# Folding the squares of the late groups on VectorE before TensorE sums them

**Profile.** How to read it: one execution, slowest core, us unless ns; L and a number is a source line. 1 busy time by engine, 2 the same in 40 slices (tenths; PEclk the granted TensorE clock), 3 DMA queues, 4 the chain that set the end, 5 groups by cost and what they waited for, 6 DMA issues and landing times.

```text
span 2796.7 us, 41962 instructions; the slowest of 8 cores (2779.6 to 2796.7 us)
## 1 busy us (share of the span) xinstructions
PE 2672.9 (96%) x13055; PEld 1190.7 (43%) x13055; DVE 1552.8 (56%) x2220; ACT 1416.3 (51%) x1570; POOL 126.5 (5%) x245
## 2 busy tenths in 40 slices
PE   3999999997899999999999999999999999999999
PEld 2444444442343443434343444343444454544444
DVE  6676667756888877776877676632112233312111
ACT  6443333434799999999999999920000122100000
POOL 0000000000000000000000001000100000011000
PEclk9999999999999999999999999999999999999999
DMA  9977767656030303122130204358787779398832
GB/s 271 151 117 125 123 119 121 121 93 106 16 61 16 61 19 58 37 42 50 40 58 19 46 16 63 59 103 188 147 169 157 163 180 225 95 170 176 180 92 68
DMA packets 77957, 288.22 MB, mean 103 GB/s; under 512 B 8848, under 2 KB 8976, under 8 KB 62768
## 3 DMA queue, kind: packets, MB, share of 16 engines
q0 software_dynamic: 33616, 176.24, 38.4%
q1 hardware_dynamic: 39520, 92.52, 11.1%
q10 hardware_dynamic: 4608, 16.78, 2.0%
HBM read 426.02 MB, written 33.62 MB: 164 GB/s over the span
## 4 chain that ended last, share of the span: by engine, by line
PE 76%; DMA 8%; DVE 6%; issue 5%; ACT 4%; DVEq 0%; ACTq 0%; SPq 0%; POOL 0%; POOLq 0%
PE big L669 26%; PE big L504 14%; PE bank L600 13%; PE big L586 12%; DMA xres<-xown 4%; ACT uring L778 3%; PE bank L555 2%; PE big L481 2%; PE big L483 2%; DMA qr<-xown 2%; DMA xres<-x2scr 1%; PE bank L546 1%; DVE kwork L980 1%; PE big L608 1%; PE bank L442 1%
## 5 line engine op out<-in xcount | busy, mean ns | idle before, releaser
L778 ACT ACTIVATE uring<-big,shift 128x1024 bf16<-128x1024 f32 (+1 forms) x1056 | 1086.1, 1125 | 88.7 <-PE big L586 72.0
L586 PE MATMUL big<-qr,KV 128*128 128x512 bf16 x2080 | 624.0, 382 | 20.6 <-ACT uring L778 10.9
L600 PE MATMUL bank<-uring,KV 128*128 128x512 bf16 x2080 | 606.8, 381 | 24.0 <-DVE praw L1020 23.1
L669 PE MATMUL big<-xnT,qr 128*128 128x512 bf16 x2816 | 622.8, 381 | 7.0 <-DVE xsum L1151 6.9
L504 PE MATMUL big<-xnT,wq 128*128 128x512 bf16 x2048 | 454.5, 380 | 6.7 <-DVE xnT L873 5.3
L669 PEld LDWEIGHTS big<-xnT,qr 128*128 128x128 bf16 x2816 | 276.0, 98 | 340.2 <-issue 16.7
L1151 DVE TENSOR_TENSOR xsum<-big,xres 128x512 f32<-128x512 f32 x128 | 88.5, 692 | 529.7 <-DMA xres<-xown 226.1
L586 PEld LDWEIGHTS big<-qr,KV 128*128 128x128 bf16 x2080 | 187.0, 98 | 317.9 <-issue 144.3
L600 PEld LDWEIGHTS bank<-uring,KV 128*128 128x128 bf16 x2080 | 201.9, 98 | 281.0 <-issue 46.9
L504 PEld LDWEIGHTS big<-xnT,wq 128*128 128x128 bf16 x2048 | 199.8, 98 | 246.9 <-issue 13.7
L980 DVE TENSOR_TENSOR kwork<-kwork,uring 128x2048 bf16<-128x2048 bf16 x204 | 249.6, 1224 | 65.8 <-ACT uring L778 63.2
(11 more groups left out here) (138 smaller groups left out, 1779.4 us busy)
## 6 DMA issues: line engine op xcount, KB each, us to landing
wq<-wqh POOLq DMA_DIRECT2D x32, 1024.0 KB, 11.0
xnT<-xt POOLq DMA_DIRECT2D x32, 1024.0 KB, 9.4
xnT<-woh POOLq DMA_DIRECT2D x48, 512.0 KB, 25.0
xnT<-wbh POOLq DMA_DIRECT2D x40, 512.0 KB, 26.0
qr<-xown SPq DMA_DIRECT2D x8, 2048.0 KB, 21.9
qr<-xt POOLq DMA_DIRECT2D x16, 1024.0 KB, 7.9
xe<-xt POOLq DMA_DIRECT2D x16, 1024.0 KB, 9.9
xres<-xown SPq DMA_DIRECT2D x64, 256.0 KB, 10.1
```

What stands on the lines that cost most here:

```text
L586: ins = t.matmul(to, key_tile(j), qr[:, 4096 + e * 512:4096 + (e + 1) * 512], start=True, stop=j < e)
L600: ins = t.matmul(ppv, value_tile(j), u_t(b, 1, i), start=(j == 0), stop=(j == e))
L669: ins = t.matmul(yps[n % NB], raw3[:, tt, c * 128:(c + 1) * 128], ws[s % 3][:, c * 512:(c + 1) * 512], start=(c == 0), stop=(c == 31 and s ...
L778: s.activation(u_t(b, len(tiles)), big[BUF["scores", b]][:, 0:n], AF.Exp, bias=shift[:], scale=SCALE).then_inc(a_exp, 1)
```

**Old kernel.**

- time, median of 3 (lowest to highest): 2801.55 us (2800.83 to 2802.55)
- profiled execution: its time, its span: 2798.28 us, 2796.7 us
- spans of the 8 cores: 2779.6 to 2796.7 us
- TensorE matmul busy: 2672.9 us (96%)
- VectorE busy: 1552.8 us (56%)
- ScalarE busy: 1416.3 us (51%)
- GpSimd busy: 126.5 us (5%)
- chain that ended last, by engine: TensorE 76%, DMA 8%, VectorE 6%, issue 5%, ScalarE 4%

**Reference program.**

```python
def _layernorm(x, axis=-1, eps=1e-5):
    m = jnp.mean(x, axis=axis, keepdims=True)
    v = jnp.var(x, axis=axis, keepdims=True)
    return (x - m) / jnp.sqrt(v + eps)

# x: (1, 8192, 4096); 32 heads of 128; one key head and one value head for all
x = x + attn(_layernorm(x))      # q = x@wq, k = x@wk, v = x@wv, causal softmax, @wo
x = x + ffn(_layernorm(x))       # x@W_base.T + b_base + top-2 of 8 low-rank experts
```

**Change tried.** Behind the squaring VectorE adds the second half of the 2,048 columns to the first, and then the second half of those 1,024 to the first, in place. TensorE then sums one tile of 512 columns per part in place of four; parts 0, 2, 4, 6 and parts 1, 3, 5, 7 go to the two strips of PSUM that the even and odd chunks had. The sums of x stay as they are. A new semaphore, `d_sf`, orders the three VectorE operations.

```diff
                         x = xs[:, (c % 8) * 512:(c % 8 + 1) * 512]
                         t.matmul(st[32 * h:32 * h + 32, :], ones[:, 0:32], x,
                                  start=(c < 2), stop=(c >= 30))
-                        ins = t.matmul(st[64 + 32 * h:96 + 32 * h, :], ones[:, 0:32],
-                                       sq[:, (c % 4) * 512:(c % 4 + 1) * 512],
-                                       start=(c < 2), stop=(c >= 30))
-                    ins.then_inc(p_sq, 1)
+                    h = part % 2
+                    t.matmul(st[64 + 32 * h:96 + 32 * h, :], ones[:, 0:32], sq[:, 0:512],
+                             start=(part < 2), stop=(part >= 6)).then_inc(p_sq, 1)
...
                     x = xs[:, (part % 2) * 2048:(part % 2 + 1) * 2048]
-                    v.tensor_tensor(sq, x, x, OP.mult).then_inc(d_sq, 1)
+                    n = 8 * (g - NEARLY) + part
+                    v.tensor_tensor(sq, x, x, OP.mult).then_inc(d_sf, 1)
+                    v.wait_ge(d_sf, 2 * n + 1)
+                    v.tensor_tensor(sq[:, 0:1024], sq[:, 0:1024], sq[:, 1024:2048], OP.add).then_inc(d_sf, 1)
+                    v.wait_ge(d_sf, 2 * n + 2)
+                    v.tensor_tensor(sq[:, 0:512], sq[:, 0:512], sq[:, 512:1024], OP.add).then_inc(d_sq, 1)
```

More of the change, by code:

```diff
@@ L373, in build_nc @@
             c_xl = [sem(f"c_xl{i}") for i in range(NL)]
+            d_sf = sem("d_sf")
             d_sq, p_sq, p_eq, p_vq = sem("d_sq"), sem("p_sq"), sem("p_eq"), sem("p_vq")
```

**Estimate beforehand.** ScalarE was taken to pace the kernel, TensorE close behind. Per stretch, 11.4 us added against 4.5 free put VectorE 7 to 9 us behind; five ticks swallow part, leaving 1 to 4. Eight stretches: likeliest 21 us, 2822 us, range 2802 to 2848.

**After the run.** Run time went up by 3.2%.

The kernel with the change takes 2887.91 us (median of 4, 2886.53 to 2890.17) against 2801.19 us before: a ratio of 1.0319, 95% interval 1.0307 to 1.0332. It is slower by 86.7 us; 2822 us was forecast, with a range that ended at 2848. A ratio is to the kernel before, timed beside the kernel in question.

What follows compares the result with a forecast made beforehand.

Steps and rivals of the forecast that it cites:

- TensorE gains almost nothing: TensorE's 32-column sums already run side by side in two rounds; two rounds would remain after the change.
- the engine that paces these ticks: Between about 670 and 1635 us: ScalarE, one exponential of 1.13 us per tick, with TensorE close behind.
- 11.4 us per stretch: VectorE's added time over a stretch's eight parts: 1.12 us of additions and 0.30 of gaps per part.
- the loss in the right place: In the stretches of squares; VectorE catching up in the 96 us behind each gives lost ScalarE ticks no time back.
- 4.5 us of a stretch are free: In a stretch of squares VectorE is busy 31.54 of 36 us, so 4.5 us could take additions.
- The window from which it read the 4.5 us: A 36 us stretch of squares: VectorE busy 31.54 us, ScalarE 34.41, TensorE 34.54.
- the five ticks between the squares and their sum: Five ticks of 1.13 us, 5.7 us, between squares and TensorE's sum, swallow part of VectorE's delay.
- the backlog: VectorE falls behind by 7 us in a stretch, or 9 if half of the free time is gaps.
- forecast of 10 to 30 us: Loss over all eight stretches, likeliest 21 us; slower by over 0.2% was given a chance of 0.78.
- the credit: What was set against VectorE's added work per stretch: 4.5 us free, and five ticks (5.7 us) swallowing part of the rest.
- about 1 to 4 us per stretch: The delay left per stretch, holding up copies, inversions and additions that free buffers for TensorE and ScalarE.

**Why the prediction was wrong.**

The main cause: in the stretches in which the squares of the late groups are made, VectorE's queue had hardly any time that the additions could use, so that their work and the gaps that they bring came out as time. (The late groups are the eight groups of rows whose statistics are made inside the attention loop; a stretch is 38 of the loop's ticks of one exponential each, and took 42.7 us for the third group before.) The 64 pairs of additions are 64 x (0.69 + 0.43) = 71.5 us of work, and the eight stretches together grew by 83.5 us, the kernel by 86.7. With the additions made into a buffer that nobody reads, and TensorE's sums as before, the kernel took 2884.28 us, ratio 1.0307 against 1.0319 for the change; the same additions in ticks without squares gave a ratio of 1.0035.

Point by point:

- The prediction said that TensorE gains almost nothing, since its 32-column sums run side by side. Right: with TensorE's half alone, one sum of squares per part and no folds, the ratio was 1.0000 (0.9989 to 1.0012). The Trainium skill, in "TensorE: Matmul & The Clock Gate", part 3 on packing small matmuls, has matmuls of few output columns run concurrently when their outputs lie in different groups of 32 partitions. The trace agrees: sums of x and of squares start within 0.01 us of each other.
- It took ScalarE for the engine that paces these ticks, with TensorE close behind. In the third stretch before, the chain of waits lay on TensorE (its two main groups of matmuls hold 35.3% and 29.5%). The sum hardly rests on this.
- It priced a part's additions at 1.12 us and their gaps at 0.30 us, 11.4 us per stretch. The operations were right (692 and 426 ns in the trace after); the gaps were 1.6 us per stretch in place of 2.4. So 10.5 us per stretch, close enough. It also put the loss in the right place: the ticks between the stretches took 695.2 us before and 695.3 after and gave nothing back.
- It said that 4.5 us of a stretch are free on VectorE. This is the step that failed. The 4.5 us were idle time, not free time. In the true third stretch before, 952.7 to 995.4 us, VectorE was busy 38.24 of 42.7 us. Of the 4.46 us of idle time 2.6 were gaps of at most 0.17 us from one operation to the next, and 1.9 were two waits, 0.54 us for TensorE's sum and 1.4 us at the stretch's end. After, it was busy 46.88 of 52.2 us; the short gaps had grown to 4.0 us, as the folds bring their own, and the waits still took 1.3 us. So these waits shrank by 0.6 us, where 4.5 us had been called free. Over all eight stretches VectorE had 29.9 us of longer waits before, and 30.7 after.
- That this total stayed the same is in part chance. In the eighth stretch such waits shrank from 5.5 to 1.9 us, and it grew least, by 6.8 us. In the first, fourth, fifth and sixth they grew by 1.2 to 2.9 us each, and these stretches grew most, by 11.4 to 13.6 us. There TensorE, delayed by VectorE, ran for some microseconds at its lower clock (mean granted clock 0.82 in the first stretch and 0.94 in the other three, before 0.87 and 1.00), and VectorE waited for it in turn, 5.25 us at once in the fifth. The prediction had no term for this; by TensorE's longer busy time it is worth up to about 18 us, an estimate.
- The window from which it read the 4.5 us, 937 to 973 us, was also misplaced: it took all stretches to be evenly spaced, but the first one is longer (64.2 us), and the third began only at 952.7. Of the idle time in that window 3.1 us lay ahead of the stretch (VectorE busy 12.58 of 15.7 us) and 1.3 inside it (18.96 of 20.3). That the whole true stretch also has 4.46 us of idle time is chance.
- It said that the five ticks between the squares and their sum, 5.7 us, swallow part of the backlog. That failed too. Five ticks apart in program order were not 5.7 us in the trace: before, TensorE's sum began 0.2 to 6.0 us after the end of its squares, 2.1 us in the median of the 64 parts, by the timelines. After, TensorE waited for the last fold in 29 of 64 parts, 30.4 us in all, and 20.3 us of waiting for VectorE's copies of weighted values became 44.8. With the first fold alone, some 6.2 us more per stretch and so less than the 4.5 + 5.7 us that it called free or swallowed, the kernel was still slower by the ratio 1.0189.
- It had no term for the way back: VectorE waiting until TensorE has read the single buffer of squares. Such waits were 12.6 us before and 13.6 after, so they grew by 1.0 us only. With two buffers they were gone and the ratio fell from 1.0319 to 1.0243, some 21 us; whether the kernel before would have gained as much by a second buffer is not known, so how much of the loss hangs on it stays open.

The forecast of 10 to 30 us thus had the way and the place of the loss right and the credit wrong: it left about 1 to 4 us per stretch, where 83.5 / 8 = 10.4 us were measured.

**What to carry to other kernels.**

Before calling idle time of an engine free, look at what ended each piece of it. Here 4.46 us of idle time in a stretch of 42.7 us were 2.6 us of short gaps, which grow with the number of operations, and two waits of 1.9 us together that shrank by 0.6 us only. A page's average of 56% busy says nothing of it. Place such a window by an event of the trace (here the exponential of a known tick), not by even spacing. Eight 32-column sums side by side took two rounds here, and taking three of them away left two rounds and bought nothing; the same additions on VectorE cost 3% in a full stretch and 0.35% in the ticks next to it. And an engine that makes TensorE wait can pay again: behind a wait of 3.58 us TensorE's granted clock was 0.50, and VectorE then waited 5.25 us for it.

**What the runs showed of the hardware that was not expected.**

VectorE's operations do not halve in time with their columns: 1220, 692 and 426 ns for the squares of 2,048 columns and the additions of 1,024 and 512. From the last two, 512 columns take 266 ns, so about 160 ns of each is there whatever the size. The Trainium skill, in "VectorE: DVE Perf Modes", the section on the TRN2 errata, says that an operation on SBUF pays a fixed term on top of its columns, about 150 cycles at 0.96 GHz as measured there; that would be 156 ns, an estimate from its figures, and the trace agrees.

TensorE's clock followed its waits inside the stretches. In the change's fifth stretch TensorE made no matmul from 1268 to 1270 us and was granted 0.50 from 1270 to 1276, the lower of its two levels (1.2 and 2.4 GHz), while VectorE and ScalarE did nothing from 1272 to 1276. At 0.50 it made 6 matmuls in 2 us, at 1.00 it made 13. Not every comparison shows a cost: the third stretch took 53.3 us at a mean granted clock of 0.94 with the folds that nobody reads, and 52.2 us at 1.00 in the change.
